# A decoder kernel: causal attention sums values and ones in one array pass, and VectorE adds the residual in the last two stages

### Which function is being tuned?

```python
# causal attention: 16 heads of 64, one shared k and v
xn = layernorm(x, g1); q = xn @ Wq.T; k, v = split(xn @ Wkv.T)
q, k = l2norm(q * 16) * 4, l2norm(k) * 4
sim = where(causal_mask, max_neg, einsum('bhid,bjd->bhij', q, k))
out = einsum('bhij,bjd->bhid', softmax(sim), v)
x = _layernorm(x + layernorm(out @ Wout.T, g2))
# single-head cross attention on 77 context rows
x = _layernorm(x + softmax((x @ Wq + bq) @ (ctx @ Wk + bk).T * 128 ** -0.5) @ (ctx @ Wv + bv))
# gated network, two GELU layers of 512
h = silu(x @ w1.T * s1) * (x @ w2.T * s2)
h = gelu(gelu(h @ h1.T * t1) @ h2.T * t2)
x = _layernorm(x + h @ w3.T * s3)
```

### What was edited?

In causal attention the values are stored with ones on either side. One product per half now yields 64 columns of weighted sums and 64 of denominators, in the two banks of one tile. ScalarE takes the logarithm in two halves, across partitions, and VectorE multiplies in two halves. The squares of queries 1 to 4 move to the end of the odd slots, behind the exponential of the denominators and, in slot 5, ahead of the square of the output. The store's last product moves to the start of slot 7 on VectorE. In the last two stages the product with the centering matrix is dropped and VectorE adds output and residual from memory into `t1`, which the square and the last product read.

```diff
-        vv = sb("vv", [128, 2, NB, DH])
-        ones = sb("ones", [128, DH])
+        vv = sb("vv", [128, 2, NB, 3, DH])
...
-        pattn = ps("pattn")
-        pden = ps("pden")
+        pattn = ps("pattn", 1024)
...
-                    for bank, w in ((pattn, vv[:, p, b, :]), (pden, ones[:])):
-                        for odd in range(2):
-                            op = mm(bank[64 * odd:64 * odd + 64, :], w, pr[:, j % 2, odd, :], start=True, stop=True,
-                                    skip_group_check=True)
-                    op.then_inc(*pea.step("a"))
+                    for odd in range(2):
+                        w = vv[:, p, b, 1 - odd:3 - odd, :].rearrange("p i d -> p (i d)")
+                        mm(pattn[:, 512 * odd:512 * (odd + 1)], w, pr[:, j % 2, odd, :], start=True, stop=True
+                           ).then_inc(*pea.step(f"a{odd}"))
...
-                        if u := piece(LENGTH, g, p, k, front, main):
-                            squares(*u)
+                        if k == 3:
+                            if u := piece(LENGTH, g, p, k, front, main):
+                                squares(*u)
...
-                            A(den[:], pden[:], ACT.Ln).then_inc(*sdt.step("ln"))
+                            for odd in range(2):
+                                act.wait_ge(*pea.at(f"a{odd}", r))
+                                op = A(den[64 * odd:64 * odd + 64, :],
+                                       pattn[64 - 64 * odd:128 - 64 * odd, 512 * odd:512 * (odd + 1)], ACT.Ln)
+                            op.then_inc(*sdt.step("ln"))
+                        if done:
                             act.wait_ge(*sdt.at("ln", r))
                             A(den[:], den[:], ACT.Exp, scale=-1.0).then_inc(*sdt.step("inv"))
+                        if k % 2:
+                            if u := piece(QUERY, g, p, k, front, main):
+                                squares(*u)
...
+                        if tail and k == 7:
...
+                            V.tensor_tensor(xo[:, q, :], pm[:, 0:N], t3[:], ALU.mult).then_inc(*vo.step("out"))
...
-                            V.tensor_tensor(attn[:, pu, QP * hh:QP * (hh + 1), SEQ * b:SEQ * (b + 1)],
-                                            pattn[:].rearrange("p (i t) -> p i t", i=QP),
-                                            den[:].rearrange("p (i t) -> p i t", i=QP), ALU.mult
-                                            ).then_inc(*vat.step("n"))
+                            for odd in range(2):
+                                half = slice(64 * odd, 64 * odd + 64)
+                                op = V.tensor_tensor(
+                                    attn[half, pu, QP * hh:QP * (hh + 1), SEQ * b:SEQ * (b + 1)],
+                                    pattn[half, 512 * odd:512 * (odd + 1)].rearrange("p (i t) -> p i t", i=QP),
+                                    den[half, :].rearrange("p (i t) -> p i t", i=QP), ALU.mult)
+                            op.then_inc(*vat.step("n"))
...
# single-head attention; the gated network likewise, with a tensor_tensor addition
-                        mm(po[:], S["center"], xt[:, q, :], start=True, stop=False, skip_group_check=True)
...
-                        A(t2[:], po[:], ACT.Square, bias=S["c_bo"][:, 1:2]).then_inc(*so.step("sq"))
+                        act.wait_ge(*vo.at("sum", g - 1))
+                        A(t2[:], t1[:], ACT.Square).then_inc(*so.step("sq"))
...
+                    if tail:
+                        dve.wait_ge(*peo.at("out", g - 1))
+                        dve.wait_ge(load_t, 16 * g)
+                        if begun(g - 2):
+                            dve.wait_ge(*vo.at("out", g - 2))
+                        V.scalar_tensor_tensor(out=t1[:], in0=po[:], scalar=S["c_bo"][:, 1:2], in1=xt[:, q, :],
+                                               op0=ALU.add, op1=ALU.add).then_inc(*vo.step("sum"))
                     if main:
                         dve.wait_ge(*pem.at("s", g))
```

More of the change, by code:

```diff
@@ L1274, in causal_phase @@
         gmt = tr("gmt", "m0 m1")
-        pea = tr("pea", "a")
+        pea = tr("pea", "a0 a1")
         sdt = tr("sdt", "ln inv")
@@ L1339, in _ @@
                 gp = nc.gpsimd
-                gp.memset(ones[:], 1.0).then_inc(*made.step("ones"))
+                gp.memset(vv[:], 1.0).then_inc(*made.step("ones"))
                 gp.memset(shift[:], 0.5 * SHIFT * float(np.log(2.0))).then_inc(*made.step("shift"))
@@ L1510, in step @@
                             if begun(r - 2):
-                                act.wait_ge(*pea.at("a", r - 2))
+                                act.wait_ge(*pea.at("a1", r - 2))
                             for odd in range(2):
@@ L1514, in step @@
                                   ).then_inc(*ext.step(f"e{odd}"))
-                        if u := summed(g, p, k, main, tail):
-                            _, _, j, r = u
-                            act.wait_ge(*pea.at("a", r))
+                        done = summed(g, p, k, main, tail)
+                        if done:
+                            _, _, j, r = done
                             if begun(r - 1):
                                 act.wait_ge(*vat.at("n", r - 1))
-                            A(den[:], pden[:], ACT.Ln).then_inc(*sdt.step("ln"))
+                            for odd in range(2):
[3 more added lines that the diff above has]
+                            op.then_inc(*sdt.step("ln"))
+                        if done:
                             act.wait_ge(*sdt.at("ln", r))
                             A(den[:], den[:], ACT.Exp, scale=-1.0).then_inc(*sdt.step("inv"))
+                        if k % 2:
+                            if u := piece(QUERY, g, p, k, front, main):
+                                squares(*u)
                         if k == 4:
@@ L1548, in step @@
                     for k in range(SLOTS):
+                        if tail and k == 7:
+                            dve.wait_ge(*so.at("rstd2", g - 1))
+                            if begun(g - 2):
+                                dve.wait_ge(store, 16 * g - 16)
+                            V.tensor_tensor(xo[:, q, :], pm[:, 0:N], t3[:], ALU.mult).then_inc(*vo.step("out"))
                         if u := piece(UNIT, g, p, k, front, main):
@@ L1566, in step @@
                             if begun(g - 1):
-                                dve.wait_ge(*pea.at("a", UNITS * g - 1))
-                            V.tensor_copy(vv[:, q, :, :], pn[:, 0:NB * DH].rearrange("p (b d) -> p b d", b=NB)
+                                dve.wait_ge(*pea.at("a1", UNITS * g - 1))
+                            V.tensor_copy(vv[:, q, :, 1, :], pn[:, 0:NB * DH].rearrange("p (b d) -> p b d", b=NB)
                                           ).then_inc(*vf.step("v"))
@@ L1593, in step @@
                             V.tensor_tensor(t1[:], t1[:], xt[:, q, :], ALU.add).then_inc(*vo.step("sum"))
[L1594 to L1598, removed]
                 drive(dve, G, step)
@@ L1630, in single_phase @@
         small = sb("small", [128, 3, NB])
+        t1 = sb("t1", [128, N])
         t2 = sb("t2", [128, N])
@@ L1653, in single_phase @@
         so = tr("so", "sq ln rstd")
-        vo = tr("vo", "out")
+        vo = tr("vo", "sum out")
         def heads(ap):
@@ L1669, in step @@
                         if begun(g - 1):
-                            sp.wait_ge(*peo.at("out", g - 1))
+                            if begun(g - 2):
+                                both = [(load_t, 16 * g), vo.at("sum", g - 2)]
+                                wait_all(sp, *(both if p == 0 else reversed(both)))
+                            else:
+                                sp.wait_ge(load_t, 16 * g)
                         sp.dma_start(xt[:, p, :], xres[:, here]).then_inc(load_t, 16)
@@ L1705, in step @@
                     if tail:
-                        pe.wait_ge(load_t, 16 * g)
                         pe.wait_ge(*sm.at("p", g - 1))
                         if begun(g - 2):
-                            pe.wait_ge(*vo.at("out", g - 2))
-                        mm(po[:], S["center"], xt[:, q, :], start=True, stop=False, skip_group_check=True)
+                            pe.wait_ge(*vo.at("sum", g - 2))
                         for b in range(NB):
                             op = mm(po[:, SEQ * b:SEQ * (b + 1)], vv[:, q, 128 * b:128 * (b + 1)],
-                                    pt_sb[:, q, SEQ * b:SEQ * (b + 1)], start=False, stop=True, skip_group_check=True)
+                                    pt_sb[:, q, SEQ * b:SEQ * (b + 1)], start=True, stop=True)
                         op.then_inc(*peo.step("out"))
@@ L1756, in step @@
                     if tail:
-                        act.wait_ge(*peo.at("out", g - 1))
-                        A(t2[:], po[:], ACT.Square, bias=S["c_bo"][:, 1:2]).then_inc(*so.step("sq"))
+                        act.wait_ge(*vo.at("sum", g - 1))
```

(22 more changed lines are left out.)

### What does the profiler show before the change?

The page is one execution under the profiler, slowest core; times in us unless marked ns, Lnnn a source line. Parts: engine busy times, 40 slices in busy tenths (PEclk is TensorE's granted clock), DMA queues, the critical chain, the costliest instruction groups (busy, mean ns, idle before and its releaser), DMA issues. The chain is left out here.

```text
span 3473.2 us, 44194 instructions
## 1 busy us (share of the span) xinstructions
PE 3122.7 (90%) x12438; PEld 1669.8 (48%) x12438; DVE 1767.0 (51%) x2623; ACT 1993.0 (57%) x3736; POOL 1151.4 (33%) x954
## 2 busy tenths in 40 slices
PE   5888888799999999957679999999998879999999
PEld 2333333477777777722234444444444634444443
DVE  5999999455555555589934333333333311111110
ACT  4676676266666666545657777777775523333333
POOL 4778778222222222256623333333332000000000
PEclk8999999799999999988889999999999979999999
DMA  3545544100000000011100000000001300000000
GB/s 99 165 141 159 159 140 141 47 18 22 16 22 18 20 22 16 14 45 48 42 22 14 14 18 14 14 14 14 14 17 43 124 27 19 21 21 21 18 18 15
DMA packets 104264, 159.17 MB, mean 46 GB/s; under 512 B 11904, under 2 KB 44560, under 8 KB 104208
## 3 DMA queue, kind: packets, MB, share of 16 engines
q1 hardware_dynamic: 97872, 144.89, 12.4%
q10 hardware_dynamic: 6336, 13.60, 1.3%
HBM read 85.77 MB, written 4.72 MB: 26 GB/s over the span
## 5 line engine op out<-in xcount | busy, mean ns | idle before, releaser
L1355 POOL TENSOR_TENSOR d_pr<-d_pr,d_keep 128x512 f32<-128x512 f32 x256 | 320.4, 1273 | 566.7 <-ACT d_pr L1513 566.7
L770 POOL TENSOR_TENSOR b_pn<-b_e,b_inv 128x616 f32<-128x616 f32 x128 | 161.3, 1260 | 605.4 <-DVE b_inv L951 605.4
L256 POOL TENSOR_TENSOR a_bx<-a_bcopy,a_drive_u 128x512 f32<-128x512 f32 x256 | 319.9, 1270 | 17.2 <-DVE a_state L523 11.9
L523 DVE TENSOR_TENSOR_SCAN a_state<-a_decay,a_bx 128x512 f32<-128x512 f32 x256 | 311.2, 1215 | 2.4 <-POOL a_bx L256 1.9
L276 PE MATMUL a_py<-a_prod,consts 128*128 128x512 f32 x512 | 293.2, 657 | 2.3 <-DVE a_t L503 1.2
L1908 PE MATMUL f_ph<-f_hb,wb 128*128 128x512 f32 x512 | 232.8, 599 | 6.3 <-ACT f_hb L1943 6.3
L447 ACT ACTIVATE a_decay<-a_delta,neg_a 128x508 f32<-128x508 f32 x256 | 174.1, 682 | 102.1 <-DVE a_state L523 101.9
L1908 PE MATMUL f_ph<-f_ha,wb 128*128 128x512 f32 x512 | 229.0, 596 | 2.3 <-DVE f_ha L1972 2.3
L926 DVE TENSOR_REDUCE b_peak<-b_pscore 128x8 f32<-128x616 f32 x128 | 102.3, 799 | 216.4 <-PE b_pscore L807 216.4
L876 ACT ACTIVATE b_yy<-b_py,y_bias 128x154 f32<-128x154 f32 x512 | 169.4, 382 | 67.6 <-PE b_py L816 67.5
L1577 DVE TENSOR_SCALAR d_ln<-d_pn 128x512 f32<-128x512 f32 (+1 forms) x160 | 101.8, 636 | 197.5 <-PE d_pn L1408 197.5
(11 more groups left out here) (283 smaller groups left out, 6570.4 us busy)
## 6 DMA issues: line engine op xcount, KB each, us to landing
a_bcopy<-rows SPq DMA_DIRECT2D x256, 256.0 KB, 3.5
wb<-in_wb ACTq DMA_DIRECT2D x14, 480.0 KB, 3.7
a_xf<-in_x SPq DMA_DIRECT2D x16, 256.0 KB, 3.8
a_xt<-in_x ACTq DMA_DIRECT2D x16, 256.0 KB, 2.9
x<-a_xo SPq DMA_DIRECT2D x16, 256.0 KB, 2.3
b_xf<-x SPq DMA_DIRECT2D x32, 128.0 KB, 2.0
b_xt<-x SPq DMA_DIRECT2D x32, 128.0 KB, 2.0
x<-b_xo SPq DMA_DIRECT2D x32, 128.0 KB, 2.0
```

Source lines behind the costliest of these rows:

```text
L256: gp.tensor_tensor(bx[:, k % 4, :], bcopy[:, k % 4, :], drive_u[:, p, :], ALU.mult).then_inc(*bxt.step("bx"))
L523: V.tensor_tensor_scan(state[:, j % 2, :], decay[j % 2][:], bx[:, j % 4, :], 0.0, ALU.mult, ALU.add).then_inc(*vs.step("scan"))
L770: gp.tensor_tensor(heads(pn[:, j % 2, :]), heads(e[:, j % 2, :]), over(inv[:, j % 2, :], CTX), ALU.mult).then_inc(*pnt.step("n"))
L1355: gp.tensor_tensor(half, half, keep[:].unsqueeze(1).to_broadcast([128, QP, SEQ]), ALU.mult).then_inc(*gmt.step(f"m{odd}"))
```

### What were the times without the change?

| part | value |
|---|---|
| profiled execution | 3474.93 us, span 3473.2 us |
| TensorE busy | 3122.7 us (90%) |
| ScalarE busy | 1993.0 us (57%) |
| VectorE busy | 1767.0 us (51%) |
| GpSimd busy | 1151.4 us (33%) |
| 2000 to 2100 us, causal attention | TensorE 98.06, ScalarE 74.61, VectorE 39.54 us busy, clock 1.00 |
| 2700 to 2800 us, mostly single-head attention | TensorE 80.15, ScalarE 46.97, VectorE 35.37 us busy, clock 0.94 |
| 3000 to 3100 us, gated network | TensorE 99.13, ScalarE 34.27, VectorE 17.86 us busy, clock 1.00 |

### What was predicted before the run?

TensorE was taken to bound causal attention (97 to 98% busy) and the last stage (99%), the softmax's exponential the single-head stage. The terms +12, +2 and -13 us gave about 3475 us, range 3454 to 3491.

### Faster or slower?

About level: a run takes 0.43% less time than it did.

The changed kernel takes 3458.14 us (3453.15 to 3460.7, 6 runs) against 3473.61 us before (3470.51 to 3479.95, 6 runs): a ratio of 0.9957, 95% interval 0.9947 to 0.9968. It is faster by 15.5 us; 3475 us had been forecast. The profiled execution has a span of 3459.0 us against 3473.2.

What follows compares the result with a forecast made beforehand.

Steps and rivals of the forecast that it cites:

- single-head stage: Single-head attention: centering product and its 1.13 us wait go, VectorE's residual addition comes; nothing or +3 us expected, +2 in the sum.
- exponential of the softmax: Single-head attention: with VectorE adding the residual before the next maxima, this exponential comes at 2755.25 as before, so no gain.
- Causal attention: Causal-attention stage: ScalarE's delays less two product gains of 0.06 us make 0.38 us a group, some +12 us.
- the gain of the full-width products: Causal attention, TensorE: two full-width products take some 1.8 us instead of 1.87, gaining 0.06 us in each of 128 units.
- the cost of the second logarithm: Causal attention, ScalarE: about 0.5 us back to back per unit; lengths start 0.24 us later in slot 6, 0.5 by slot 0.
- ScalarE's squares holding up TensorE: Causal attention: TensorE already waits 0.50 us a group for squares that follow the logarithm and exponential; ScalarE has little room.
- The gated network: Last stage, TensorE 99% busy: centering product, two records of some 0.43 us, goes from 16 groups; -13 us.
- one way to a clearly faster kernel: Causal attention: if ScalarE's slack takes the second logarithm, the stage gains 8 us and the kernel takes 3453 us; faster 0.33.
- The lower clock: Single-head attention: the less busy TensorE may be granted a lower clock; given as reason for nothing or +3 us.

### Why was the prediction wrong?

The main cause of the measured outcome: the single-head stage, for which next to nothing was forecast, gained 14.29 us. Before the change its round of 7.51 us was a loop: the product with the centering matrix, weighted sums, projections, variance, logarithm and exponential on ScalarE, VectorE's last product, which reads the one output bank, and the centering product of the next group into that bank. The change takes this product out of the loop and frees the bank early. With the change in this stage alone the kernel took 3458.79 us against 3474.93; with all products of before, but two output banks and the centering product moved ahead of the wait for the weights, it took 3452.37.

- **The single-head stage, forecast at +2 us, measured -14.29.** The forecast set the end of the centering product and of the wait before it against VectorE's added work, and said that the exponential of the softmax "comes where it came before", so that nothing would be gained. The step that failed is to take this exponential for the limit of the round. It does come in its old place: 3.32 us behind the end of the copy of the weights (2750.06 to 2753.38), where it was 3.17 before (2752.08 to 2755.25). But the way from it to the next copy fell from 3.78 us (2755.25 to 2759.03) to 2.88 (2753.38 to 2756.26). Before, GpSimd had the weights ready at 2757.29; TensorE transposed them only at 2757.57, behind the variance in its order, and ScalarE copied them only at 2759.03, behind the logarithm and exponential of that variance. So the softmax chain had slack, and the late variance set both the copy and VectorE's last product, for which the next centering product waited. Without the centering product ahead of the sums TensorE reaches the variance 3.48 us behind the copy instead of 4.63, and the softmax chain becomes the limit, at 6.68 us a round. The Trainium skill, Perfetto Trace Analysis, "Matmuls", says that independent groups of matmuls should rotate through PSUM banks so that emptying one overlaps the next; this trace agrees: with two banks, and the centering product ahead of the weights, the round went from 7.51 to 6.20 us. What the second bank gave without the move, or the dropped product with the bank still held, no run shows.

- **Causal attention, forecast at +12 us, measured +10.45, close by luck: two errors cancel.** The first mis-sized term is the gain of the full-width products, forecast at 0.06 us a unit: from the product ahead to the product behind it measured 0.24 us (2.39 to 2.15 us) in three of the four units and 0.19 in the fourth, 0.9 us a group. Four half-width products also cost 0.10 us ahead of them: the gap there falls from 0.53 to 0.43 us when they become full-width. The Trainium skill, TensorEngine Tiling (Array Packing), "Key Properties", says that a change of tiling mode drains TensorE; the trace agrees, by these 0.10 us. The second is the cost of the second logarithm. It was taken to last about 0.5 us behind the first and to delay TensorE's products over the squares by 0.24 us in slot 6 of a group's eight slots (0 to 7) and 0.5 us by slot 0 of the next group. In this stretch each pair of logarithms delays the exponential by 1.23 us from the first one's start, where one took 0.61, so the second adds 0.62. From the scores of slot 4 (1874.06 us before, 1875.75 after) the time to the product over the squares grew by 0.45 us in slot 6 (7.54 to 7.99) and by 1.04 in slot 0 (13.16 to 14.20). With the logarithm taken once, of a constant, and the denominators left out, a group fell from 27.73 to 26.55 us in the mean, so the second logarithm costs 1.18 us a group, and the products' gain is real but hidden behind it. The mechanism that was named, ScalarE's squares holding up TensorE, is the one that the trace shows: TensorE's wait for them from 1900 to 2500 us went from 11.0 to 33.4 us.

- **The gated network, forecast at -13 us, measured -12.71.** TensorE is the limit there, 99.13 us in 100, and 0.86 us a group went with the centering product.

- **The sum.** 12 + 2 - 13 was about 1 us, and 10.45 - 14.29 - 12.71, with 2.35 us of scatter ahead of these stages, is -14.2. The term with the wrong sign, 16 us off, is nearly the whole difference. The forecast had named one way to a clearly faster kernel, 3453 us, if ScalarE's slack took up the second logarithm; it did not, and that the measured 3458.14 us lies near this figure is luck. The lower clock that was feared for a less busy TensorE did not show: it was granted 1.00 from 2700 to 2780 us before and after, and TensorE was as busy as before, 68.37 us of these 80 against 68.74.

### What carries over to other kernels?

When a chain is found that would keep a stage at its old time, it must also be shown to close the round in the old trace: add up a whole round, from a wait back to the same wait, and see which engine is late at each join. An output bank that is filled early and read by the last operation of a group ties two groups together; a second bank, or a copy out of it at once, unties them. A product that does not need what it waits behind belongs in front of that wait. A saving on TensorE that is paid for on the engine which feeds its next product is kept only where that engine has room in the same slots, whatever its mean share says.

### What did the runs show of the hardware?

Four float32 products of 512 columns on half of the array's width each, in pairs side by side, took 1.86 us from start to next start, and two full-width ones with the same results 1.72, and 0.10 us less in front: in pairs, half-width products gain nothing over full-width ones here. A logarithm of 64 partitions of 512 elements took 0.59 us, one of 128 partitions 0.58, so splitting it by partitions doubles the cost. The Trainium skill, ScalarE: Activation LUTs, "Step-by-step: what each stage is for", gives one element per cycle and lane; the equal times for 64 and 128 partitions agree with it. VectorE likewise took 0.69 us for a product of 512 elements on 64 as on 128 partitions.
